# A two-layer graph network: 816 instead of 784 edge tiles counted in layer one, 192 instead of 200 in layer two

**Profile.** One profiled execution on the slowest core, in us unless ns is written; L12 is line 12 of the kernel. 1 busy time (PEld: TensorE's weight loads), 2 busy tenths in 40 slices (PEclk: granted clock), 3 DMA queues, 4 the chain that ended last, 5 costly groups with the idle time before them and its releaser, 6 DMA issues.

```text
span 2848.6 us, 47957 instructions
## 1 busy us (share of the span) xinstructions
PE 2439.7 (86%) x15058; PEld 2182.9 (77%) x15058; DVE 1324.3 (46%) x3459; ACT 1443.9 (51%) x3300; POOL 2084.2 (73%) x2160
## 2 busy tenths in 40 slices
PE   2888999999999985778889788899889788788888
PEld 1788889988888884667778677788778777777777
DVE  7866666766676633332332534433431233333332
ACT  7766565555444324455454654554544444444443
POOL 4777777777777667777777777777767777777774
PEclk8578999999999987889999999999999889899999
DMA  8444444444444436333333333333333334343442
GB/s 249 126 120 119 117 125 124 128 127 123 130 129 124 120 105 207 117 104 106 108 106 108 112 108 113 111 109 113 104 98 107 117 114 120 114 117 116 121 117 77
DMA packets 162449, 342.47 MB, mean 120 GB/s; under 512 B 39627, under 2 KB 92809, under 8 KB 162194
## 3 DMA queue, kind: packets, MB, share of 16 engines
q0 software_dynamic: 102912, 280.90, 34.2%
q1 hardware_dynamic: 58604, 56.08, 6.2%
q10 hardware_dynamic: 678, 2.40, 0.3%
HBM read 311.95 MB, written 27.27 MB: 119 GB/s over the span
## 4 chain that ended last, share of the span: by engine, by line
POOL 39%; PE 34%; issue 15%; DVE 5%; ACT 4%; DMA 2%; DVEq 2%; SPq 0%; ACTq 0%
POOL rows L836 39%; PE psum L1934 8%; PE psum L1974 6%; PE psum L1808 5%; PE psum L1821 5%; PE psum L1855 4%; PE psum L1784 2%; PE psum L1792 1%; DMA rows<-h_rows,src_idx 1%; ACT big L1040 1%; PE psum L1962 1%; PE psum L1884 1%; DVE e_keys L1374 1%; DVE big L1608 1%; PE psum L1877 1%
## 5 line engine op out<-in xcount | busy, mean ns | idle before, releaser
L836 POOL DMA_INDIRECT rows<-h_rows,src_idx x2142 | 2052.5, 958 | 697.6 <-issue 639.1
L1934 PE MATMUL psum<-onehot,rows 128*128 128x128 f32 x5452 | 834.2, 300 | 259.5 <-DMA rows<-h_rows,src_idx 195.8
L1934 PEld LDWEIGHTS psum<-onehot,rows 128*128 128x128 f32 x5452 | 788.0, 212 | 335.4 <-DMA rows<-h_rows,src_idx 217.2
L994 ACT ACTIVATE onehot<-iota_p,typed 128x128 f32<-128x128 f32 x1368 | 417.9, 388 | 434.6 <-PE psum L1934 433.6
L1608 DVE TENSOR_TENSOR big<-big,psum 128x256 f32 x788 | 332.1, 421 | 603.9 <-PE psum L1934 478.3
L1855 PEld LDWEIGHTS psum<-onehot,rows 128*128 128x128 f32 x3116 | 492.4, 210 | 48.7 <-DMA rows<-h_rows,src_idx 16.6
L1855 PE MATMUL psum<-onehot,rows 128*128 128x80 f32 x3116 | 484.3, 285 | 16.0 <-DMA rows<-h_rows,src_idx 13.3
L1808 PE MATMUL psum<-big 128*128 128x256 f32 x1372 | 397.7, 390 | 4.2 <-DVE big L1400 4.2
L1974 PE MATMUL psum<-store,big 128*128 128x256 f32 x1568 | 346.4, 379 | 0.0
L949 ACT ACTIVATE e_node<-e_far,one 128x512 f16<-128x512 f16 x246 | 177.6, 722 | 318.9 <-PE psum L1792 196.6
L1974 PEld LDWEIGHTS psum<-store,big 128*128 128x128 f32 x1568 | 297.9, 190 | 40.6
(11 more groups left out here) (186 smaller groups left out, 1604.9 us busy)
## 6 DMA issues: line engine op xcount, KB each, us to landing
rows<-h_rows,src_idx POOLq DMA_INDIRECT x2142, 2.9
h_rows<-h SPq DMA_DIRECT2D x49, 128.0 KB
rest_rows<-x SPq DMA_DIRECT2D x49, 128.0 KB
w<-rest_rows SPq DMA_DIRECT2D x49, 128.0 KB, 2.9
rows<-in_x_dram SPq DMA_DIRECT2D x12, 512.0 KB, 9.3
h_rows<-big SPq DMA_DIRECT2D x12, 512.0 KB, 5.1
x_in<-in_x_dram SPq DMA_DIRECT2D x48, 128.0 KB
out_dram<-w SPq DMA_DIRECT2D x48, 128.0 KB
```

Source lines behind the costliest of these rows:

```text
L836: pool.indirect_dma_start(out=rows[:, b, k], out_offset=None, in_=table, in_offset=bass.IndirectOffsetOnAxis(ap=of[:, k:k + 1], axis=0),). ...
L994: last = nc.scalar.activation(onehot[:, seq % 2, k], iota_p[:], ACT.Square, bias=typed[:, order1[r], k:k + 1], scale=-1.0)
L1934: mm = nc.tensor.matmul(of[:, c * P:(c + 1) * P], rows[:, b, k, c * P:(c + 1) * P], onehot[:, seq % 2, k], start=first_one, stop=last_one)
```

**Timings so far.**

| | before |
|---|---|
| time, median of 3 (range) | 2855.49 us (2853.82 to 2856.26) |
| profiled execution: its time, its span | 2850.51 us, 2848.6 us |
| TensorE matmul busy (PE) | 2439.7 us, 86% |
| GpSimd busy (POOL) | 2084.2 us, 73%, x2160 |
| VectorE, ScalarE busy | 1324.3 us (46%), 1443.9 us (51%) |
| gathers (L836) | x2142, 958 ns mean, 697.6 us idle before them, of it 639.1 "issue" |
| chain that ended last | POOL 39%, PE 34%, issue 15% |
| granted TensorE clock, whole run | 0.921 |

**Reference program.**

```python
h = relu(layernorm(x))
agg = segment_sum(h[src], dst)                       # layer one: sum over the edges of each node
x = x + relu(((1 + eps) * h + agg) @ W1 + b1) @ W2 + b2
h = relu(layernorm(x))
msg = einsum('ni,rio->rno', h, weight)[edge_type, src]
agg = segment_sum(msg, dst)                          # layer two: one weight matrix for each type
x = x + agg * 0.5**0.5 + h_bias + (h @ loop_weight) * 0.5**0.5
```

**Patch.** In layer one the counted tiles grow by four groups (784 to 816), and as many groups are no longer gathered. The added tiles form bins of one tile each, the widest kind (10 nodes). `hot_layout` gives 14 super groups before and 16 after. In layer two, groups 0 to 21 are counted, 22 and 23 are set aside and gathered last, 24 and 25 are counted; before, 0 to 24 were counted and 25 was set aside. So 192 tiles are counted instead of 200, in 9 super groups as before, and 172 groups gathered instead of 171. In layer two a staged super group is turned two slots later. The node tiles of layer one start no earlier than round 8. Some side buffers move, and the check values get an entry more.

```diff
-    HG = GB
+    HG = GB + 4
     HT = HG * KT
     NR = NG - HG
...
-               (470, 666, 2), (666, 784, 1))
+               (470, 666, 2), (666, 784, 1), (784, HT, 1))
...
-    ASIDE, ASIDE1 = 2, 1
+    ASIDE, ASIDE1 = 2, 2
...
-    HG1 = 25
-    HT1 = HG1 * KT
+    LOW1, MORE1 = 22, 2
+    FIRST1 = LOW1 + ASIDE1 + MORE1
+    HT1 = (LOW1 + MORE1) * KT
...
-    NR1 = NG - HG1
-    order1 = list(range(HG1 + ASIDE1, NG)) + list(range(HG1, HG1 + ASIDE1))
-    REGIONS1 = ((0, 56, 8), (56, 112, 4), (112, HT1, 2))
+    NR1 = NG - LOW1 - MORE1
+    order1 = list(range(FIRST1, NG)) + list(range(LOW1, LOW1 + ASIDE1))
+    REGIONS1 = ((0, 56, 8), (56, 112, 4), (112, LOW1 * KT, 2), (FIRST1 * KT - MORE1 * KT, FIRST1 * KT, 2))
+
+    def counting(tile):
+
+        return tile if tile < LOW1 * KT else tile - ASIDE1 * KT
+
+    def counted_tile(n):
+        return n if n < LOW1 * KT else n + ASIDE1 * KT
+
     bins1, supers1 = hot_layout(N, E, REGIONS1, W1N, B1)
+    bins1 = [(counting(a), counting(z - 1) + 1) for a, z in bins1]
...
+    CHECKED = 8
...
-        r = ready
+        r = max(ready, CHECKED)
         while r in plan:
...
     def turned_by(s):
 
-        return staged_by(s - 1)
+        return staged_by(s - 1 if s < LATE else s - 3)
...
-                low = NN * m if NN * m < HT else NN * m - HT
+                low = NN * m if NN * m < HT else counted_tile(NN * m - HT)
...
-                nc.vector.tensor_scalar(e_key1[:, (t - HT) % NE1], iota_h[:], flat_typed[:, t - HT:t - HT + 1], None,
+                tile = counted_tile(t - HT)
+                nc.vector.tensor_scalar(e_key1[:, (t - HT) % NE1], iota_h[:], flat_typed[:, tile:tile + 1], None,
                                         ALU.is_equal).then_inc(s_made, 1)
```

More of the change, by code:

```diff
@@ L188, in gnn_program @@
     NE1 = 2
-    NR1 = NG - HG1
-    order1 = list(range(HG1 + ASIDE1, NG)) + list(range(HG1, HG1 + ASIDE1))
-    REGIONS1 = ((0, 56, 8), (56, 112, 4), (112, HT1, 2))
+    NR1 = NG - LOW1 - MORE1
[5 more added lines that the diff above has]
+        return n if n < LOW1 * KT else n + ASIDE1 * KT
     bins1, supers1 = hot_layout(N, E, REGIONS1, W1N, B1)
+    bins1 = [(counting(a), counting(z - 1) + 1) for a, z in bins1]
     NBIN1, NSUP1 = len(bins1), len(supers1)
-    starts1 = [bins1[a][0] for a, _ in supers1]
     HOT1 = 105
@@ L198, in gnn_program @@
     assert HT1 <= QUARTER and HT1 <= HT and HT1 % NN == 0 and KEYS1 % 4 == 0 and KB <= 512 and R % 4 == 0
-    assert node_at(HT1) + W1N + 8 < P and DENSE == NA
+    assert node_at(FIRST1 * KT) + 8 < P and LOW1 * KT % NN == 0 and ASIDE1 * KT % NN == 0 and DENSE == NA
     all_bins = bins + [(HT + a, HT + z) for a, z in bins1]
@@ L210, in gnn_program @@
     clear_at = range(piece_slot(PIECES) + 4, piece_slot(PIECES) + 8)
+    CHECKED = 8
+    assert KT * CHECKED > piece_slot(FLAGGED) + 1
     zero_at = {}
@@ L281, in turned_by @@
     def turned_by(s):
-        return staged_by(s - 1)
+        return staged_by(s - 1 if s < LATE else s - 3)
     def supers_by(s):
         return turned_by(s - 1)
-    assert all(dense1_by[min(dense1_at[i] + 4, len(dense1_by) - 1)] <= (i + 1) * DENSE for i in range(NSUP1))
+    assert all(dense1_by[min(dense1_at[i] + 6, len(dense1_by) - 1)] <= (i + 1) * DENSE for i in range(NSUP1))
     assert all(dense_by[min(dense_at[i] + 4, NSLOT - 1)] <= (i + 2) * DENSE for i in range(NSUP))
@@ L304, in ring_needs @@
         return sum(1 for j in tiles if j <= top - RING // P)
-    BIN_REGIONS = ((HT1, 296, 8), (296, 392, 4), (392, 592, 4), (592, 784, 2), (784, 1128, 2),
+    BIN_REGIONS = ((LOW1 * KT, (LOW1 + ASIDE1) * KT, 8), (FIRST1 * KT, 296, 8), (296, 392, 4), (392, 592, 4), (592, 784, 2), (784, 1128, 2),
                    (1128, 1176, 1), (1176, NG * KT, 1))
@@ L332, in final_ready @@
         for r in range(1, NR1 - ASIDE1):
-            if node_at((HG1 + ASIDE1 + r) * KT) - DRIFT >= P * (j + 1):
+            if node_at((FIRST1 + r) * KT) - DRIFT >= P * (j + 1):
                 return r
@@ L420, in gnn_program @@
         zero1 = sb("zero1", [P, 1])
-        check = sb("check", [P, 2, 20])
-        bound = sb("bound", [P, 2, 20])
+        check = sb("check", [P, 2, 21])
+        bound = sb("bound", [P, 2, 21])
         broken = check
@@ L469, in gnn_program @@
         SIDE = 2 * LIST + 2 * HT + 513 + P
-        starts_f, offs_f = spare(1, SIDE, NBIN)[0:1], spare(1, SIDE + NBIN, NBIN)[0:1]
-        drift, steps = spare(1, SIDE + 2 * NBIN, NSUP)[0:1], agg[0:1].rearrange("p c n -> p (c n)")[:, 0:NG]
+        starts_f, offs_f = more[0:1].rearrange("p t d -> p (t d)")[:, 0:NBIN], spare(1, SIDE, NBIN)[0:1]
+        drift, steps = spare(1, SIDE + NBIN, NSUP)[0:1], agg[0:1].rearrange("p c n -> p (c n)")[:, 0:NG]
         early = hidden[0:1].rearrange("p c n -> p (c n)")
         starts1_f, offs1_f = early[:, 0:NBIN1], early[:, NBIN1:2 * NBIN1]
-        assert SIDE + 2 * NBIN + NSUP <= CCOLS and NG <= D and 6 * GE <= CCOLS and 2 * NBIN1 <= D
+        assert SIDE + NBIN + NSUP <= CCOLS and NBIN <= 3 * D and NG <= D and 6 * GE <= CCOLS and 2 * NBIN1 <= D
         def late(a, cols):
@@ L489, in gnn_program @@
         wloop = store[:, C * R * D:C * (R + 1) * D].rearrange("p (c d) -> p c d", c=C)
+        behind = store[:, C * (R + 1) * D:C * (R + 1) * D + D]
         h1t = bias_r[:].rearrange("p (c n) -> p c n", c=C)
@@ L492, in gnn_program @@
         out_sb = [w2[:, n] for n in range(2)]
-        assert CNT1 <= CCOLS and C * (R + 1) * D <= C * (HOTW + RING + SLACK) and TCOLS <= HCOLS
+        assert CNT1 <= CCOLS and C * (R + 1) * D + D <= C * (HOTW + RING + SLACK) and TCOLS <= HCOLS
         def tiles_at(view, n):
@@ L502, in gnn_program @@
                       for t in range(0, n, 4)]
-        homes += [(more[:], 3), (tiles_at(keys[:, 0:3 * D], 3), 3), (tiles_at(lows[:, HT1:HT1 + 2 * D], 2), 2),
-                  (tiles_at(local[:].rearrange("p g k -> p (g k)")[:, 0:3 * D], 3), 3),
+        homes += [(more[:], 3), (tiles_at(keys[:, 0:3 * D], 3), 3), (tiles_at(lows[:, FIRST1 * KT:FIRST1 * KT + 2 * D], 2), 2),
+                  (tiles_at(local[:].rearrange("p g k -> p (g k)")[:, 0:2 * D], 2), 2), (tiles_at(behind, 1), 1),
                   (tiles_at(agg[:].rearrange("p c n -> p (c n)"), 1), 1),
@@ L509, in gnn_program @@
         home_start = [sum(n for _, n in homes[:k]) for k in range(len(homes))]
-        assert len(h1_at) == NT and HT1 + 2 * D <= HT and 3 * D <= min(HT, NR * KT)
+        assert len(h1_at) == NT and FIRST1 * KT + 2 * D <= HT and 3 * D <= HT and 2 * D <= NR * KT
         slow_wrel = late(C * SQ, C * R * D).rearrange("p (c r d) -> p c r d", c=C, r=R)
@@ L1122, in _ @@
                             (6, WS - 1), (7, WS - 1), (8, WS - 1), (9, B1 - 1), (10, W1N - B1), (11, P - W1N),
-                            (12, P * (JOINT + 1) - 1), (13, P - 1), (14, P - WS)) + tuple(
+                            (12, P * (JOINT + 1) - 1), (13, P - 1), (14, P - WS), (19, B1 - 1), (20, WS - 1)) + tuple(
                                 (16 + n, w - 1) for n, (_, _, w) in enumerate(WIDTHS[:-1])):
@@ L1198, in group_lists @@
                     last = nc.vector.tensor_copy(base_i[:, a:z].unsqueeze(2), of[0:1])
-                    if a >= HG:
-                        last = nc.vector.tensor_tensor(local[:, a - HG:z - HG], dst_all[:, a:z],
-                                                       of.broadcast_to([P, NG // 4, KT]), ALU.subtract)
+                    if z > HG:
+                        w = max(a, HG)
+                        last = nc.vector.tensor_tensor(local[:, w - HG:z - HG], dst_all[:, w:z],
+                                                       of[:, w - a:].broadcast_to([P, z - w, KT]), ALU.subtract)
                 last.then_inc(s_local, 1)
@@ L1234, in type_list @@
                     in1=types, op0=ALU.mult, op1=ALU.add)
-                for a, z, step in ((0, HG1, NA * B1), (HG1, GB, WS)) if b == 0 else ((0, GB, WS),):
+                for a, z, step in ((0, LOW1, NA * B1), (LOW1, LOW1 + ASIDE1, WS), (LOW1 + ASIDE1, FIRST1, NA * B1),
+                                   (FIRST1, GB, WS)) if b == 0 else ((0, GB, WS),):
                     part = typed[:, b * GB + a:b * GB + z, ks].rearrange("p g k -> p k g")
@@ L1241, in spans @@
             def spans(row, op):
-                nc.vector.tensor_reduce(check[:, row, 9:10], flat_typed[:, 0:HT1], axis=AX.X, op=op)
-                nc.vector.tensor_reduce(check[:, row, 6:7], flat_typed[:, HT1:(NG - 1) * KT], axis=AX.X, op=op)
+                for n, a, z in ((9, 0, LOW1), (19, LOW1 + ASIDE1, FIRST1), (20, LOW1, LOW1 + ASIDE1), (6, FIRST1, NG - 1)):
+                    nc.vector.tensor_reduce(check[:, row, n:n + 1], flat_typed[:, a * KT:z * KT], axis=AX.X, op=op)
                 nc.vector.tensor_reduce(check[:, row, 7:8], typed[:, NG - 1, 0:WHOLE], axis=AX.X, op=op)
@@ L1265, in hot_spans @@
                 nc.vector.tensor_reduce(check[0:1, row, 10:11], offs1_f, axis=AX.X, op=op)
```

(13 more changed lines are left out.)

**Predicted.** It took GpSimd's gathers as layer one's limit before, TensorE after (1.31 us per gather, 980 us against 986). Gains of 5 + 5 + 7 less 5 made 12 us: 2843 us, range 2822 to 2862.

**Outcome.** Change in run time: +1.2%.

| | before | after |
|---|---|---|
| median of 4 (range) | 2854.65 us (2851.64 to 2856.26) | 2889.34 us (2882.72 to 2891.12) |
| ratio, 95% interval | | 1.0117 (1.0104 to 1.0130) |
| span of the profiled execution | 2848.6 us | 2889.2 us |
| gathers of layer one, first start to last end | 779, 53.1 to 1050.0 us: 997 us | 747, 53.7 to 1089.5 us: 1036 us |
| first gather of layer two | 1072.8 us | 1111.3 us |

The account below looks back on a forecast made before the run.

Parts of the forecast that it names:

- the pace of TensorE before the change: Layer one, 300 to 1000 us: TensorE busy 671 of 700 us for 553 gathers, about 1.21 us each, against GpSimd's 1.27.
- The price, 36 us: Layer one, TensorE: dense 57 us plus counts 11 less scatters 18 is 50 us, times 0.73 for overlap, 36 us.
- The 40 us of gathers: Layer one, GpSimd: 32 gathers fewer save 40 us, shrinking to about 5 as TensorE becomes the limit, 980 us against 986.
- The layer-two terms: Layer two: eight counted tiles fewer return about 5 us, later turning gains 7, one more gathered group costs about 4.6.
- The wait for ScalarE's staging: Layer two: turning two slots later removes most of TensorE's 18.9 us wait for ScalarE, say 7 us on the path.
- The added group: End of layer two: one group more gathered costs its 32 records on TensorE, about 4.6 us at the scatter's price.
- the 5 us that eight counted tiles fewer were to give back: Layer two: counting eight tiles fewer returns about 5 us.
- The strongest rival: Layer one: TensorE stalls 2% more once leading, 1001 us, and layer two returns nothing: about 2873 us; chance of slower 0.16.

**Why the prediction was wrong.**

Forecast was a gain of 12 us, 2843 us in a range of 2822 to 2862; measured were 2889.34 us, a loss of 34.7 us (1.17%, interval 1.04 to 1.30%).

**The main cause.** 32 more tiles are counted in layer one, and these need two more super groups; each super group is multiplied by all 49 node tiles, in float32, however few tiles it holds, and by the layout's rule the sixteenth holds three tiles. These 98 dense matmuls cost the time. Left out of the changed kernel again (96 of 784, spread evenly), they took it from 34.7 us slower to 4.7 us faster than before, 39.4 us (the kernels before of the two comparisons agree within 0.1 us); 98 such matmuls added to the kernel before, with nothing else changed, made it 32.5 us slower. The layer-one part of the change alone made it 33.3 us slower.

**The step that failed** is the pace of TensorE before the change. The prediction set it from TensorE's busy time, 671 of 700 us for 553 gathers, 1.213 us each (550 gathers and 1.220 us, if those across an edge of two windows are counted once), and took the rest, 4% in that stretch, and 52 us over the layer's 997 us (997 - 779 x 1.213), as room into which the added matmuls would go. Most of that room was not there: 98 dense matmuls added to the kernel before, 42 us by the price below, made it 32.5 us slower (interval 27 to 45), so some 10 us found room, at most 15. From 300 to 1000 us the waits of TensorE before the change nearly add up to the 29 us of its idle time, and all but 5.5 us are for its own chain of results, not for gathered rows (L1884 and L1877 are products of the node tiles, L1855 is the scatter, L1808 the dense matmul, L1792 the count):

```profile
PE psum L1884 <- ACT hidden L970: 10.1, 4, 3.6
PE psum L1855 <- DMA rows<-h_rows,src_idx: 5.5, 7, 1.8
PE psum L1808 <- DVE big L1400: 4.2, 7, 1.2
PE psum L1877 <- DVE agg L1508: 3.3, 2, 2.7
PE psum L1792 <- ACT e_node L949: 2.8, 3, 1.5
PE psum L1792 <- DVE big L1400: 2.5, 8, 0.6
```

5.5 us in 700 is what it waited for the gathers, 13.3 us over the layer, and GpSimd waited 22.8 us for it. So the two engines were level, with hardly any room in either; after the change TensorE never waits for rows, and GpSimd waits 108.5 us for it. Whether TensorE led a little before is not shown: with two level engines, too, work added to one would come through and work taken off the other would give little. With the price added to the measured length, and nothing counted for the gathers, the sum is 997 + 36 = 1033 us for the gathers of layer one; measured were 1036, forecast 980. So the price of the added matmuls was about right, and the base it was added to was 52 us too low. That the sum comes within 3 us is in part luck: it leaves out the gain by fewer gathers and also the waits for VectorE's additions, which rose from 6.7 to 23.0 us between 300 and 1000 us.

**The price, 36 us, held.** The prediction scaled overlapping busy times by 0.73, a rough way that came out right. The timeline of TensorE before gives it directly (start, us, records of one run):

```profile
560.67 0.37 PE L1792 MATMUL psum<-e_keys,e_node 128*128 128x490 f16 x1
560.88 0.59 PE L1808 MATMUL psum<-big 128*128 128x256 f32 x2
561.31 0.38 PE L1866 MATMUL psum<-ident,big 128*128 128x128 f32 x2
561.53 0.57 PE L1855 MATMUL psum<-onehot,rows 128*128 128x80 f32 x4
561.93 0.37 PE L1792 MATMUL psum<-e_keys,e_node 128*128 128x490 f16 x1
562.14 0.59 PE L1808 MATMUL psum<-big 128*128 128x256 f32 x2
562.57 0.57 PE L1855 MATMUL psum<-onehot,rows 128*128 128x80 f32 x4
```

From start to start a dense matmul takes 0.43 us, two scatters 0.40, a count 0.21. So 98 x 0.43 + 32 x 0.21 - 64 x 0.20 = 36 us. The durations printed, 0.59 and 0.57, overlap and would give too much. The Trainium skill, "FP8 and Floating Point Precision", section TensorE Precision Notes, says that true float32 goes through the array in four passes. At the granted clock of 1.00, the 2.4 GHz level, and one column a clock, as the count shows (490 columns in 0.21 us), 256 columns four times are 0.427 us by estimate, and the trace agrees with 0.43. In the runs the dense matmuls came through at 95% of that price where they were left out of the changed kernel (39.4 of 41 us), and at 77% where they were added to the kernel before (32.5 of 42 us, with the whole inside the interval).

**The 40 us of gathers.** Forecast was that 5 us of them would be left as a gain. With 32 gathers fewer and every matmul kept, the kernel before was 14.5 us faster (interval 9.7 to 17.7): gathers did set the pace of a part of layer one. With the 98 dense matmuls added as well, the same gathers gave 5.9 us, not certainly more than none. In the change none of it is to be seen, since GpSimd's waits for TensorE rose by 85.7 us. With the dense work back near its old amount (688 matmuls, before 686), all the rest of the change together gains 4.7 us, less than the 14.5 us that the gathers gave alone; in the one profiled execution layer one is then as long as before. So something in the rest of the layer-one part seems to use up that gain. Its longer waits for VectorE may be the reason; that stays open.

**How full TensorE is cannot be read from its busy share.** The Trainium skill, "Perfetto Trace Analysis", section Identifying the Most-Contended Engine, says that matmul busy time is no good measure of how near TensorE is to its peak, and offers two others in its place, the share of peak operations (MFU) and the busy share of weight loads. The trace agrees with the first: TensorE was busy 96% in the kernel before from 300 to 1000 us, and 95% in the kernel after, where it is the limit. It does not bear out the weight loads: they were busy 613 of 700 us before and 602 after, 88 and 86%, and of 42 us of added matmuls 32.5 came through. Nothing here tests MFU.

**The layer-two terms.** Forecast was a gain of 7 us; alone, that part measured 6.5 us faster, interval 8.6 us faster to 0.6 us slower. The wait for ScalarE's staging fell from 18.9 to 12.3 us, less than forecast. The added group has one scatter of 32 records near the end of the chain that ended last, 3.57 us there against the 4.6 forecast. For the 5 us that eight counted tiles fewer were to give back no run has a number of its own. Whether the part gains in the whole change is open: there the stretch from the first gather of layer two to the end is 2 us longer than before.

**The strongest rival that the prediction named**, TensorE stalling once it leads layer one, had the direction and half the size (2873 us, 18 us slower); it too began from the low base.

**What to carry to other kernels.**

When two engines look level, ask of the trace how long each waits for the other's product. Where neither waits long (here 13.3 and 22.8 us in about 1000), neither has much room, whatever its busy share leaves over; idle time that is the latency of an engine's own chain does not take added work. Price added work from start to start in the timeline, add it to the measured length of the stage and not to a busy time, and count little for work taken off only one of two level engines. When work moves between two ways of doing it, look for the term that comes in steps: here three tiles opened a super group with 49 float32 matmuls, 21 us of TensorE (49 x 0.43).

**What the runs showed of the hardware.**

A float32 matmul of 256 columns holds TensorE 0.43 us and one float16 matmul of 490 columns 0.21 us, so a dense matmul costs two counts. A saving on one engine came through partly and by stage: 40 us less of gathering gave 14.5 us alone, and 5.9 us, within the noise, when TensorE carried 42 us more. TensorE was busy 96% of a stretch of 700 us, and of its 29 us of idle time 5.5 were waits for gathered rows.
